# Layer 1's cross-attention: keys in three rounded passes, turned queries by copying, and a new order of TensorE's work in a unit

### What is the reference?

```python
xn = layer_norm(x, gamma_x, beta_x)            # x: the context
ln = layer_norm(latents, gamma_l, beta_l)
q = (ln @ Wq).reshape(b, m, h, d)
k_x, v_x = split(xn @ Wkv)
k_l, v_l = split(ln @ Wkv)
k_x = rope_rotate_k(k_x)                       # k * cos + turned(k) * sin
k, v = concatenate([k_x, k_l]), concatenate([v_x, v_l])
sim = einsum('bhid,bhjd->bhij', q * d ** -0.5, k)
out = einsum('bhij,bhjd->bhid', softmax(sim), v)
return out.reshape(b, m, inner) @ Wo
```

### What does the change do?

- The keys' weights and the context's columns are each split into a rounded high part and a low part (fp32r), and the keys are the sum of three passes (high with high, high with low, low with high; `PASSES`), as layer 0's scores are made already. ScalarE now copies both halves of the context's columns into the high part, and VectorE subtracts it for the low part. The columns have one buffer instead of two.
- The turned queries are no longer products with a second weight: ScalarE copies them from the first ones' bank with 32 rows exchanged and a sign.
- TensorE's order in a pass of the loop: the next unit's keys first; both halves of the next context's columns in the middle, with the average's two halves between and behind them; the next unit's scores before this unit's transposes. VectorE's order stays, but for the context's columns, which all come behind the next unit's keys.
- The latents' keys have one buffer, and are made at n = 7; loads and buffers are moved to suit.

```diff
@@ scalar_program
     def context_columns(b, kk):
-        act.wait_ge(k.p4_cT, 2 * (2 * b + kk) + 2)
-        act.activation(k.ctxT_buf[b % 2][:, kk, BANK:2 * BANK], TP[1], ACT.Copy).then_inc(k.a4_cT, 1)
+
+        for hf in range(2):
+            act.wait_ge(k.p4_cT, 2 * (2 * b + kk) + hf + 1)
+            if b and kk == 0:
+                act.wait_ge(k.p4_K, 8 * b)
+            act.activation(k.ctxT_hl4[0][:, kk, hf * BANK:(hf + 1) * BANK], TP[hf], ACT.Copy).then_inc(k.a4_cT, 1)
+
+    def turned_queries(t, ps):
+
+        act.wait_ge(k.v4_q, 2 * t + 2)
+        for h in range(2):
+            for u in range(2):
+                at, to = h * S + (1 - u) * 32, h * S + u * 32
+                m = act.activation(k.q_bd4[to:to + 32, 1, :, :, h * S:(h + 1) * S],
+                                   ps[at:at + 32, :].rearrange("p (m b q) -> p m b q", m=M4, b=BT), ACT.Copy,
+                                   scale=1.0 - 2.0 * u)
+        m.then_inc(k.a4_qkl, 1)
...
-            if n % 4 == 2 and b + 1 < B:
-                context_columns(b + 1, 0)
...
             if n % 4 == 2 and b + 1 < B:
+                context_columns(b + 1, 0)
                 context_columns(b + 1, 1)
...
-            if t < T - 1 and n == 5:
-                latent_keys(t + 1, TP[0])
+            if t < T - 1 and n == 7:
+                turned_queries(t + 1, TP[0])
+                latent_keys(t + 1, TP[1])
@@ vector_program
     def context_columns(b, kk):
-        dve.wait_ge(k.p4_cT, 2 * (2 * b + kk) + 1)
-        dve.tensor_copy(k.ctxT_buf[b % 2][:, kk, 0:BANK], TP[0]).then_inc(k.v4_cT, 1)
+
+        for hf in range(2):
+            cols = slice(hf * BANK, (hf + 1) * BANK)
+            dve.wait_ge(k.a4_cT, 2 * (2 * b + kk) + hf + 1)
+            dve.tensor_tensor(k.ctxT_hl4[1][:, kk, cols], TP[hf], k.ctxT_hl4[0][:, kk, cols],
+                              ALU.subtract).then_inc(k.v4_cT, 1)
...
+    def queries4(t, ps):
+        dve.wait_ge(k.p4_q, t + 1)
+        for h in range(2):
+            r = slice(h * S, (h + 1) * S)
+            dve.tensor_copy(k.q_bd4[r, 0, :, :, r],
+                            ps[r, :].rearrange("p (m b q) -> p m b q", m=M4, b=BT)).then_inc(k.v4_q, 1)
...
-            if m_ == 2 and b + 1 < B:
-                context_columns(b + 1, 0)
...
             if m_ == 2 and b + 1 < B:
+                context_columns(b + 1, 0)
                 context_columns(b + 1, 1)
...
             if t < T - 1 and n == 7:
-                queries4(t + 1, TP)
+                queries4(t + 1, TP[0])
             transposed4(q)
@@ tensor_program
+    def queries4(t, ps):
         pe.wait_ge(k.v4_xT, t + 1)
...
+        for m_ in range(M4):
+            for kk in range(KD):
+                m = pe.matmul(ps[:, m_ * P:(m_ + 1) * P], k.w_q4[:, kk, m_ * P:(m_ + 1) * P], k.xT4[:, kk, :],
+                              start=kk == 0, stop=kk == KD - 1)
+        m.then_inc(k.p4_q, 1)
...
         for kk in range(KD):
-            m = pe.matmul(KPS[:, cols], k.w_k4[:, kk, m_ * P:(m_ + 1) * P], k.ctxT_buf[b % 2][:, kk, cols],
-                          start=kk == 0, stop=kk == KD - 1)
+            for w, c in PASSES:
+                m = pe.matmul(KPS[:, cols], k.w_k4_hl[w][:, kk, m_ * P:(m_ + 1) * P], k.ctxT_hl4[c][:, kk, cols],
+                              start=kk == 0 and w + c == 0, stop=kk == KD - 1 and w == 1)
         m.then_inc(k.p4_K, 1)
...
     for t in range(T):
         for n in range(8):
             q, b = 8 * t + n, 2 * t + n // 4
             more = n % 4 == 2 and b + 1 < B
+            if q + 1 < 8 * T:
+                keys4(q + 1, 0)
+                keys4(q + 1, 1)
 
             if q:
                 pe.wait_ge(k.v4_PT, 2 * q)
...
-            if more:
-                context_columns(b + 1, 0)
...
-            if q + 1 < 8 * T:
-                keys4(q + 1, 0)
-                keys4(q + 1, 1)
...
             if more:
-                context_columns(b + 1, 1)
+                context_columns(b + 1, 0)
...
-            if t < T - 1 and n == 5:
-                latent_keys(t + 1, TP[0])
             if t < T - 1 and n == 7:
-                queries4(t + 1, TP)
-            if q >= 2:
+                queries4(t + 1, TP[0])
+                latent_keys(t + 1, TP[1])
+            if more and q >= 2:
+                average4(q // 2 - 1, 0, range(0, KC // 2))
+            if more:
+                pe.wait_ge(k.v4_cT, 4 * b + 6)
+                context_columns(b + 1, 1)
+            if more and q >= 2:
+                average4(q // 2 - 1, 0, range(KC // 2, KC + 1))
+            if not more and q >= 2:
                 average4(q // 2 - 1, n % 2)
+            if q + 1 < 8 * T:
+                scores4(q + 1)
...
             transposed4(q)
-            if q + 1 < 8 * T:
-                scores4(q + 1)
             if q >= 3 and n % 2 == 1:
                 values4(q // 2 - 1)
```

More of the change, by code:

```diff
@@ L92, in semaphores @@
         signal(n) for n in ("v3_angle", "a3_trig", "p3_mm", "a3_sq", "v3_sum", "a3_root", "v3_x"))
[L94 to L97, removed]
+    k.d_g4, k.g4_made, k.g5_zero, k.v4_var, k.a4_sd, k.v4_rows = (
+        signal(n) for n in ("d_g4", "g4_made", "g5_zero", "v4_var", "a4_sd", "v4_rows"))
+    k.v4_xs, k.p4_xT, k.v4_xT, k.p4_q, k.v4_q, k.p4_kl, k.a4_qkl, k.v4_kbias = (
+        signal(n) for n in ("v4_xs", "p4_xT", "v4_xT", "p4_q", "v4_q", "p4_kl", "a4_qkl", "v4_kbias"))
     k.p4_cT, k.v4_cT, k.a4_cT, k.p4_K, k.v4_kcs, k.p4_S, k.v4_nb, k.a4_exp, k.v4_P, k.p4_T, k.v4_PT, k.a4_PT = (
@@ L142, in storage @@
     k.mask, k.ident16 = sb("mask", [P, S], dt=BF16), sb("ident16", [P, P], dt=BF16)
-    k.stats_c = sb("stats_c", [P, B * KC, 6])
     k.mean_c, k.rstd_c = sb("mean_c", [P, B * KC]), sb("rstd_c", [P, B * KC])
@@ L146, in storage @@
     k.q_bd4 = k.q_bd1[:, :, :, :].rearrange("p (a m) b q -> p a m b q", a=2)
-    k.xs4, k.turn4, k.beta4, k.kbias4 = (sb("xs4", [P, D]), sb("turn4", [P, 2]), sb("beta4", [P, KD]),
-                                         sb("kbias4", [P, M4]))
+    k.xs4, k.beta4, k.kbias4 = sb("xs4", [P, D]), sb("beta4", [P, KD]), sb("kbias4", [P, M4])
     k.w_r6, k.count6 = sb("w_r6", [P, KD, E]), sb("count6", [P, 2 * E])
@@ L204, in storage @@
         k.xs1, k.xT1 = sb("xs1", [P, D], tmp), sb("xT1", [P, KD, P], tmp)
-        k.y1 = sb("y1", [P, D], tmp)
+        k.y1, k.stats_c = sb("y1", [P, D], tmp), sb("stats_c", [P, B * KC, 6], tmp)
         k.qp1 = [halves(f"qp1_{n}", [P, KD, 2 * P], tmp) for n in range(2)]
@@ L213, in storage @@
         k.mx1, k.nb1, k.rs1, k.ri1 = (two(n + "1", [P, 1], tmp) for n in ("mx", "nb", "rs", "ri"))
-    k.w_q4, k.w_k4, k.w_v4 = (sb("w_q4", [P, 2, KD, M4 * P]), sb("w_k4", [P, KD, M4 * P]),
-                              sb("w_v4", [P, KD, M4 * P]))
-    k.rope4, k.w_o4, k.gb4 = sb("rope4", [P, 2, CTX]), sb("w_o4", [P, M4, D]), sb("gb4", [P, 4, D])
+    k.w_q4, k.w_k4 = sb("w_q4", [P, KD, M4 * P]), sb("w_k4", [P, KD, M4 * P])
+    k.w_k4_hl = halves("w_k4", [P, KD, M4 * P], ctx)
+    k.w_v4, k.rope4, k.gb4 = sb("w_v4", [P, KD, M4 * P]), sb("rope4", [P, 2, CTX]), sb("gb4", [P, 4, D])
+    k.w_o4 = sb("w_o4", [P, M4, D])
     k.raw4 = k.xn
[L220 to L224, removed]
+    k.ctx_buf = [sb("ctx_buf0", [P, KC, D])]
+    k.kl4, k.attn4 = sb("kl4", [P, M4, BT, S]), sb("attn4", [P, M4, P])
+    k.ctx_buf.append(sb("ctx_buf1", [P, KC, D]))
+    k.kcs4 = sb("kcs4", [P, 2, CTX])
+    with ExitStack() as tmp:
+        k.xT4, k.lat4 = sb("xT4", [P, KD, P], tmp), two("lat4", [P, BT, D], tmp)
+        k.ctxT_hl4 = halves("ctxT4", [P, KD, CTX], tmp)
+        k.prob4, k.probT4 = sb("prob4", [P, KEYS], tmp), two("probT4", [P, KC + 1, 2 * P], tmp)
+        k.u4 = sb("u4", [P, KD, 2 * P], tmp)
+        few = sb("few4", [P, 2, 3, 2], tmp)
+        k.mx4, k.nb4, k.rs4 = ([few[:, u, n, :] for u in range(2)] for n in range(3))
+    k.select, k.xe = sb("select6", [P, T, E * CAP]), sb("xe6", [P, KD, E * CAP])
+    k.w1_ring = [k.rope4[:, :, :], k.kcs4[:, :, :]] + \
         [k.big[:, 4096 * n:4096 * n + 2048].rearrange("p (k f) -> p k f", k=KD) for n in range(2)]
@@ L227, in storage @@
         [k.big[:, 4096 * n + 2048:4096 * n + 4096].rearrange("p (f d) -> p f d", d=D) for n in range(2)]
[L228 to L235, removed]
 def bank(k, n):
@@ L305, in sync_program @@
         sp.dma_start(k.ctx_raw[b % 2][:, :, :], ctx_rows[b]).then_inc(k.d_ctx[b % 2], 16)
-    sp.dma_start(k.turn4[:, :], g["turn4"]).then_inc(k.d_w4, 16)
     sp.dma_start(k.beta4[:, :], g["beta4"]).then_inc(k.d_w4, 16)
@@ L317, in sync_program @@
     sp.wait_ge(k.p1_S, 8 * (B - 1))
[L318 to L321, removed]
+    sp.dma_start(k.w_k4[:, :, :], rows("L1_xattn_Wkv")[:, :, 0:M4 * P]).then_inc(k.d_g4, 16)
+    sp.dma_start(k.w_q4[:, :, :], rows("L1_xattn_Wq")).then_inc(k.d_w4, 16)
     sp.wait_ge(k.p1_PV, 4 * (B - 1))
@@ L325, in sync_program @@
     sp.dma_start(k.rope4[:, :, :], g["rope4"].rearrange("c p t -> p c t")).then_inc(k.d_w4, 16)
```

(92 more changed lines are left out.)

### What does the profiler show before the change?

The page is one execution under the profiler, slowest core; times in us unless marked ns, Lnnn a source line. Parts: engine busy times, 40 slices in busy tenths (PEclk is TensorE's granted clock), DMA queues, the critical chain, the costliest instruction groups (busy, mean ns, idle before and its releaser), DMA issues.

```text
span 2488.9 us, 34116 instructions
## 1 busy us (share of the span) xinstructions
PE 2341.9 (94%) x13546; PEld 1902.2 (76%) x13546; DVE 1522.3 (61%) x3133; ACT 780.5 (31%) x1366; POOL 354.6 (14%) x308
## 2 busy tenths in 40 slices
PE   6999999999999999999899999999999999997489
PEld 5998989888989989987576667677676766666358
DVE  6877676676767776686665665656565656542321
ACT  2334343434334343443223232222322222222000
POOL 5333332232333322220000000000000000000000
PEclk8999999999999999999999999999999999998599
DMA  6111001011110110121100000000000000001222
GB/s 204 35 35 35 25 28 35 18 35 35 35 35 18 35 35 18 35 86 68 34 18 18 18 18 18 18 17 11 7 18 18 18 18 18 1 1 68 77 67 86
DMA packets 64830, 87.79 MB, mean 35 GB/s; under 512 B 5856, under 2 KB 55712, under 8 KB 64672
## 3 DMA queue, kind: packets, MB, share of 16 engines
q1 hardware_dynamic: 64096, 85.07, 10.5%
q10 hardware_dynamic: 576, 0.54, 0.1%
HBM read 84.55 MB, written 1.05 MB: 34 GB/s over the span
## 4 chain that ended last, share of the span: by engine, by line
PE 88%; DVE 8%; issue 2%; ACT 1%; DMA 0%; SPq 0%; ACTq 0%; DVEq 0%
PE bank L1612 13%; PE bank L1585 13%; PE bank L1893 10%; PE bank L1863 9%; PE bank L1848 8%; PE bank L1595 4%; PE bank L1919 2%; PE bank L1874 2%; PE bank L1558 2%; PE bank L1622 2%; PE bank L1960 1%; PE bank L2176 1%; PE bank L1967 1%; PE bank L1813 1%; PE bank L2156 1%
## 5 line engine op out<-in xcount | busy, mean ns | idle before, releaser
L1612 PE MATMUL bank<-probT_high,ctx_high 128*128 128x256 f32 x1024 | 295.8, 289 | 1.6 <-DVE probT_low L847 1.6
L1612 PE MATMUL bank<-probT_high,ctx_low 128*128 128x256 f32 x1024 | 288.2, 281 | 0.0
L1612 PE MATMUL bank<-probT_low,ctx_high 128*128 128x256 f32 x1024 | 288.1, 281 | 0.0
L484 ACT ACTIVATE probT_high<-bank 128x512 fp32r<-128x512 f32 x256 | 139.2, 596 | 461.4 <-PE bank L1595 461.4
L1893 PE MATMUL bank<-probT,ctx_buf 128*128 128x256 f32 x1024 | 235.2, 383 | 3.4 <-issue 2.9
L1863 PE MATMUL bank<-kcs,q_bd 128*128 128x512 f32 x512 | 232.8, 598 | 2.0 <-DVE kcs L1221 2.0
L1848 PE MATMUL bank<-ctxT_buf,w_k 128*128 128x512 f32 x512 | 230.6, 593 | 0.0
L1893 PEld LDWEIGHTS bank<-probT,ctx_buf 128*128 128x128 f32 x1024 | 193.2, 192 | 36.4 <-issue 9.8
L1585 PE MATMUL bank<-ctxT_high,qp_high 128*128 128x512 f32 x512 | 213.7, 417 | 5.2 <-DVE qp_low L793 5.2
L827 DVE TENSOR_REDUCE mx<-bank 128x1 f32<-128x1024 f32 x128 | 156.4, 1222 | 75.4 <-PE bank L1585 75.0
L1585 PE MATMUL bank<-ctxT_high,qp_low 128*128 128x512 f32 x512 | 201.9, 394 | 0.0
(11 more groups left out here) (300 smaller groups left out, 4125.2 us busy)
## 6 DMA issues: line engine op xcount, KB each, us to landing
ctxT_raw<-in_ctx_T SPq DMA_DIRECT2D x16, 1024.0 KB, 5.0
ctx_raw<-in_ctx SPq DMA_DIRECT2D x16, 1024.0 KB, 5.6
xn<-in_ctx SPq DMA_DIRECT2D x16, 1024.0 KB, 5.3
big<-in_L_ffn_W SPq DMA_DIRECT2D x8, 1024.0 KB, 7.6
ctxT_buf<-in_L_ffn_W SPq DMA_DIRECT2D x4, 1024.0 KB, 5.0
ctx_buf<-in_L_ffn_W SPq DMA_DIRECT2D x4, 1024.0 KB, 8.1
big<-in_L_xattn_Wq SPq DMA_DIRECT2D x1, 1024.0 KB, 5.2
big<-in_L_xattn_WkT SPq DMA_DIRECT2D x1, 1024.0 KB, 12.3
```

The source lines that it names most:

```text
L484: act.activation(k.probT1[0][:, hf * 4:(hf + 1) * 4, pr * P:(pr + 1) * P], TP[hf].rearrange("p (c q) -> p c q", c=4), ACT.Copy).then_inc(k ...
L1612: m = pe.matmul(U[:, kk * 2 * P:(kk + 1) * 2 * P], k.ctx_hl[b][a][:, c, kk * P:(kk + 1) * P], k.probT1[p][:, c, :], start=c == 0 and a + p ...
```

### What were the times without the change?

| | |
|---|---|
| time, median of 3 runs | 2492.38 us (2491.98 to 2496.53) |
| profiled execution: its time, its span | 2490.24 us, 2488.9 us |
| TensorE busy | 2341.9 us, 94% |
| VectorE busy | 1522.3 us, 61% |
| ScalarE busy | 780.5 us, 31% |
| GpSimd busy | 354.6 us, 14% |
| chain that ended last | PE 88%, DVE 8%, issue 2%, ACT 1% |

### Did it help?

Change in run time: +7.2%.

The kernel became slower: 2671.97 us (median of 4 runs, 2671.25 to 2676.87) against 2493.66 us of the kernel before on the same chip, a ratio of 1.0718 with a 95% interval of 1.0699 to 1.0737. That is 178 us more, where 72 more were forecast; 2671.97 lies above the stated range.

The account below looks back on a forecast made before the run. The prediction took TensorE as the limit before, and a longer loop through VectorE after: 11 us longer in two units, 2 shorter in the others, net 9 per eight units, times eight about 72 us, so 2560 us (2500 to 2605).

Parts of the forecast that it names:

- the stated range: Whole kernel after the change: 2500 to 2605 us around a predicted 2560 us.
- TensorE's own work gets shorter: Layer 1's 64 cross-attention units: keys 3.0 us instead of 3.6, about 39 us in all; half the query products perhaps 10.
- Slower was the forecast side: Whole kernel: chance 0.82 slower, 0.13 faster, 0.05 within 0.2%.
- the longer way through VectorE: Layer 1's units: VectorE waits through the scores, then transposes, copies and 12.6 us of its work; next keys ready after 14.3 us.
- the six other units: Units with short VectorE tails: from 0.8 us shorter to 0.6 longer each, about 2 us shorter in sum per eight units.
- the two units that turn the next context: Two units in eight: some 22 us against 15.6 from scores to scores, together perhaps 11 us longer.
- Scores ahead of the transposes: Layer 1's loop: next unit's scores precede this unit's transposes on TensorE, so 3.6 us of VectorE work is no longer hidden.
- the prediction's sum for units 2 and 6: After 14.3 us to keys: two subtractions 1.4, transposes twice 1.0, half an average 2, scores 3.6; some 22 us.

### Why was the prediction wrong: a third of the loss was on no list?

**The cause.** The three rounded passes and the copied queries were not dear: with these kept and the three changes of order undone the kernel took 2488.49 us, 0.26% under the kernel before (ratio 0.9974, 0.9963 to 0.9985). The order of work cost the rest of the way to 2671.97 us, 183 us, in three parts of like size. Put back alone in the changed kernel, the scores behind the transposes gave 53 us, the keys in the middle 64, and the first columns split ahead of the weights 80. The sum, 198, is near the 183 that all three gave together, so they add up nearly.

**What was right.** The forecast that TensorE's own work gets shorter held: in unit 3 (the units of a tile count from 0 to 7), which has no context columns, with all three orders undone a unit took 15.03 us against 15.71 before, 0.68 less, where 0.6 was said. Slower was the forecast side, and the longer way through VectorE was read well: copies, tail work, peak and turned keys were to end 14.3 us after the scores in a unit that turns the next context, and ended 13.9 after. Such a unit was to take some 22 us; the one read took 23.4, and the two of a tile took 26.6 and 24.0 in the mean.

**The step that failed: the six other units.** The prediction held that those "with short VectorE tails" would be about 2 us shorter in sum per tile. They became 7.9 us longer (units 0, 1, 3, 4, 5 and 7: 100.7 to 108.6 us). That is 9.9 us a tile beside the forecast, and over eight tiles some 79 of the 106 us by which it missed. The prediction counted only the way from scores through VectorE to the next scores, and took TensorE's own way as before, less the shorter keys. But it left out what the keys' place did. Before, they stood between a product and the next one that needs its banks copied out. Moved to the head of the unit, they no longer fill that time: TensorE waited 2.5 us for ScalarE's copy of the self-attention's keys in unit 4 and 2.6 us for VectorE's subtraction in unit 5. With the keys alone put back in the changed kernel, the six units took 101.0 us. With only the keys moved first the kernel took 2564.62 us, 76 more than with all three orders undone, and units 0, 4 and 5 bear most of it (7.9 of 9.9 us per tile). Work that is moved has two prices, what it meets at the new place and what it no longer hides at the old one; only the first was reckoned.

**The step that was mis-sized: the two units that turn the next context.** The prediction put 22 us against 15.6 for each and 11 us for both (the two differences make 12.8); 15.0 came. The prediction took 15.6 as the time before for both, which was right for unit 6 (15.6 us, then 24.0) and not for unit 2 (20.0, then 26.6). Part of the difference is in unit 2, where the output product of the tile before waited 3.2 us for VectorE's copies, a wait 0.7 us long before, and again 0.7 with the scores put back. Part is TensorE's clock, for which the sum had no term.

**The clock.** The kernel after and the one with all orders undone have the same 13674 products, but TensorE's busy time is 2363.9 us in the one and 2316.3 in the other. The difference, 47.6 us, is the same products taking longer: the mean granted clock was 0.949 in the one and 0.966 in the other, so more of them ran at the lower of the clock's two levels (1.2 of 2.4 GHz). The rest of the 181.6 us between the two spans is waiting: TensorE is idle for 306.0 us in the one and 172.0 in the other. Three stretches of the kernel after, each the work that follows a wait of TensorE (A:B, us, PE busy, granted clock, DMA): the output product of unit 2 after 3.21 us of waiting, the values of unit 4 after 2.55, and the context's columns of unit 6 after 6.16.

```profile
1840.46:1843.56 3.10, 3.10 (x9) 0.62 0.93 307
...
1886.46:1890.16 3.70, 3.70 (x9) 1.00 0.00 0
...
1930.49:1932.46 1.97, 1.97 (x9) 0.50 0.03 8
```

Two were followed by the lower level and one was not, in this tile: behind the same 2.55 us the values of unit 4 took 5.1 to 5.4 us in three of the five tiles from the third to the seventh, and 3.70 in two. The same eight transposes of the context's columns in the kernel before:

```profile
1818.35 1.06 PE L1813 MATMUL bank<-ident,ctx_buf 128*128 128x128 f32 x8 [0.84 <-issue]
```

So a wait costs its length and sometimes part of the work behind it again. The Trainium skill, in "TensorE: Matmul & The Clock Gate", section "What's actually happening", says that the array's clock is gated by how busy TensorE has been of late; the falling clock in the stage with the waits agrees, with 0.91 to 0.94 granted in layer 1's loop after, against 0.99 to 1.00 before, in stretches of 300 us. The kernel after:

```profile
1250.00:1550.00 300.00, 252.65 (x1175) 0.91 0.05 15
1550.00:1850.00 300.00, 257.90 (x1269) 0.94 0.05 15
```

The kernel before:

```profile
1250.00:1550.00 300.00, 291.12 (x1379) 0.99 0.06 18
1550.00:1850.00 300.00, 292.58 (x1437) 1.00 0.05 15
```

With all three orders undone:

```profile
1250.00:1550.00 300.00, 284.58 (x1446) 0.98 0.06 18
1550.00:1850.00 300.00, 286.50 (x1484) 0.98 0.05 15
```

So most of the clock's fall comes with the order of work and is no rival cause: with the order undone the stretches come back to 0.98, though not to the 0.99 to 1.00 of before, while passes and split columns stay.

**Scores ahead of the transposes, which the prediction blamed for the most.** In the changed kernel it acted where the prediction said: with the scores put back alone, units 2 and 6 each became 3.7 us shorter, and no other unit more than 0.5. But that is 53 us of 183. With the two other orders undone, the scores' place cost 50 us (2538.47 against 2488.49) in another way, spread as 0.4 to 1.3 us over every unit of a tile. Unit 6, with the longest VectorE tail, was only 0.8 us longer than the 17.1 with all orders undone: the scores, the columns and the average waited 3.2 us for VectorE, but the 2.3 us that the transposes had waited were saved. Elsewhere the first work behind the transposes, which the scores used to cover, waited for copies out of the banks that it needs (0.7 us in three units) or for VectorE's tail work (1.1 us in unit 3), and the output product for VectorE's copies (3.2 us instead of 0.7). So the long way through VectorE costs most where TensorE must wait at its end for more of VectorE's work, the subtractions behind the turned keys, and do further products before the scores; with those subtractions moved ahead, unit 6 fell from 24.0 to 17.9 us. Both of these were in the prediction's sum for units 2 and 6.

**Where the passes' gain went.** 0.68 us a unit over 63 units are about 43 us, but the best order tried was only 6 us faster than before (2488.49 against 2494.92 in that comparison). Most of the gain is lost in units 2 and 6, which took 21.3 and 17.1 us against 20.0 and 15.6 before. VectorE makes the second pair of subtractions there behind the next unit's keys, and TensorE waits 38.0 us for them in the loop's fifteen such units; before, it waited 20.2 us in all at the second half of the columns. And behind that wait the scores of unit 2 took 4.3 to 5.3 us in each of the second to seventh tiles, at a granted 0.71 in the one read, where they take 3.6 at 1.00. The loop from first to last scores is 8.3 us shorter than before (1048.3 against 1056.6), while the rest of the span is 7.7 us longer, 4.5 of them ahead of the first scores and 3.3 behind the last; what lengthens that rest was not tried.

**What stays open.** The late columns alone, with the two other orders undone, were not run. Their share is known from taking them away (80 us) and from the pairs: with the scores first they add 69 us (2607.64 against 2538.47), with the keys first 54 (2618.55 against 2564.62).

### What carries over to other kernels?

Before moving an engine's work to another place in its order, list what it covers where it stands: every product whose banks are being copied out while it runs. Then follow the new order through each in-order engine from one fixed point of the loop to the next, for each kind of pass by itself, since the chain and the mean share show only the mean. And look where the copies and subtractions stand that a shorter instruction needs: here the shorter keys were worth some 43 us, and the waits for a subtraction that stood behind VectorE's longest work, and the slower products after them, took most of it back.

### What did the runs show of the hardware?

In the kernel after, the clock did not follow the length of the wait just ahead. In unit 0 TensorE waits 1.18 us behind 32 products of 64 columns, and in the tile shown the average that follows took 5.41 us at a granted 0.68 (timeline, then the stretch):

```profile
1809.84 5.41 PE L1913 MATMUL bank<-probT,ctx_buf 128*128 128x256 f32 x16 [1.18 <-ACT sm L669]
1809.84:1815.25 5.41, 5.41 (x17) 0.68 0.01 3
```

After a wait of 3.57 us, at unit 2's columns, TensorE went on at 1.00. In the kernel before, the next unit's keys followed the 32 products at once, and the average behind them took 3.62 us.

Nor did the same work behind the same wait always get the same clock. From the third to the seventh tile that average took 5.25, 3.72, 5.41, 3.72 and 5.20 us, each time after 1.18 us of waiting, and the values of unit 4 took 5.16, 3.70, 3.70, 5.40 and 5.14, each time after 2.55. The output product of unit 2, after 3.2 us of waiting, took 2.60 to 3.65 us in these five tiles; in the kernel with the keys put back it took 1.99 in all five, after the same wait. So the price of a wait in these kernels is known here as a mean, not wait by wait.
